# Second pair of keys in later slots, and state sums in four 32-column tiles, in a two-layer kernel (attention-like layer, then a selective scan)

**Profiler page.** One profiled execution on the slowest core, in us unless ns is written; L12 is line 12 of the kernel. 1 busy time (PEld: TensorE's weight loads), 2 busy tenths in 40 slices (PEclk: granted clock), 3 DMA queues, 4 the chain that ended last, 5 costly groups with the idle time before them and its releaser, 6 DMA issues. The chain is left out here.

```text
span 20220.1 us, 192448 instructions
## 1 busy us (share of the span) xinstructions
PE 16360.2 (81%) x48256; PEld 5408.6 (27%) x48256; DVE 16085.7 (80%) x14598; ACT 10072.0 (50%) x15215; POOL 11954.9 (59%) x5892
## 2 busy tenths in 40 slices
PE   8788878888788887888788887888878888677766
PEld 5222222222222222222222222222222222111112
DVE  0688878888788887888788887888878888888864
ACT  1455545555455554555455554555545554555531
POOL 0566656666566665666566665666656665666630
PEclk8777777777777777777777777777777777666665
DMA  3222222222222222322222222222222222222235
GB/s 116 97 103 103 103 91 103 103 103 104 91 103 105 104 105 91 106 106 105 92 103 103 103 103 91 103 103 103 103 91 103 103 103 88 80 80 80 79 119 199
DMA packets 802567, 2060.18 MB, mean 102 GB/s; under 512 B 123837, under 2 KB 124835, under 8 KB 784852
## 3 DMA queue, kind: packets, MB, share of 16 engines
q1 hardware_dynamic: 793108, 1990.35, 28.4%
q10 hardware_dynamic: 9216, 67.11, 0.8%
HBM read 1636.69 MB, written 420.55 MB: 102 GB/s over the span
## 5 line engine op out<-in xcount | busy, mean ns | idle before, releaser
L1100 POOL TENSOR_TENSOR weighted<-h_mem,c_sb 128x1024 f32<-128x1024 f32 x4096 | 8920.8, 2184 | 3195.2 <-DVE h_mem L980 3195.2
L980 DVE TENSOR_TENSOR_SCAN h_mem<-decay_mem,h_mem,banks 128x512 f32<-128x512 f32 x8192 | 10044.4, 1268 | 305.1 <-ACT decay_mem L747 156.9
L510 PE MATMUL banks<-weighted,pick 128*64 128x512 f32 x16384 | 5929.9, 822 | 1743.0 <-POOL weighted L1100 1716.4
L747 ACT ACTIVATE decay_mem<-spread_mem,A 128x512 f32<-128x512 f32 x8192 | 5343.2, 713 | 2581.2 <-DVE h_mem L980 2489.1
L972 DVE TENSOR_TENSOR banks<-spread_mem,banks 128x1024 f32<-128x1024 f32 x4096 | 5028.1, 1228 | 579.1 <-DMA spread_mem<-u_scr 472.5
L1112 POOL TENSOR_TENSOR sp_c<-sp_c,sp_e 128x1024 f32<-128x1024 f32 x256 | 604.4, 2361 | 3697.1 <-ACT sp_c L731 3697.1
L510 PEld LDWEIGHTS banks<-weighted,pick 128*64 128x64 f32 x16384 | 1394.2, 176 | 4768.2 <-issue 2503.7
L418 PE MATMUL banks<-windows_mem,w_taps 128*32 128x512 f32 (+3 forms) x12288 | 2315.9, 577 | 0.0
L898 DVE TENSOR_TENSOR keys<-banks,bk_b 128x32 f32<-128x32 f32 x512 | 96.5, 188 | 2360.8 <-ACT x_t L668 2360.8
L754 ACT ACTIVATE c_sb<-banks 128x512 f32<-128x512 f32 x1024 | 603.5, 589 | 2519.3 <-PE banks L499 2360.7
L499 PE MATMUL banks<-dbl,onehot 32*128 32x512 f32 x2048 | 1618.8, 880 | 12.1 <-ACT dt L720 12.1
(11 more groups left out here) (117 smaller groups left out, 13015.9 us busy)
## 6 DMA issues: line engine op xcount, KB each, us to landing
spread_mem<-dt_scr SPq DMA_DIRECT2D x1024, 512.0 KB, 4.7
spread_mem<-u_scr SPq DMA_DIRECT2D x1024, 512.0 KB, 6.3
windows_mem<-in_x SPq DMA_DIRECT2D x256, 1792.0 KB, 9.9
dt_scr<-dt SPq DMA_DIRECT2D x256, 512.0 KB, 2.7
u_scr<-u SPq DMA_DIRECT2D x256, 512.0 KB, 5.2
xr_scr<-xr SPq DMA_DIRECT2D x256, 256.0 KB, 2.0
spread_mem<-xr_scr SPq DMA_DIRECT2D x64, 1024.0 KB
out<-h_mem ACTq DMA_DIRECT2D x64, 1024.0 KB, 9.4
```

The costliest lines, as they stand in the source:

```text
L510: last = nc.tensor.matmul(y_ps[h][64 * k:64 * k + 64, :], pick[:, i, :], weighted[:, (2 * m + k) % WRING, i, :], start=g == 0 and i == 0, ...
L747: last = nc.scalar.activation(decay[:, n % DRING, i, :], dt4[:, p, i, :], ACT.Exp, scale=A[:, g, 2 * p + i:2 * p + i + 1])
L980: nc.vector.tensor_tensor_scan(states(par, n)[:, i, :], decay[:, n % DRING, i, :], unit_ps[:, i, :], states(1 - par, n)[:, i, CH - 1:CH], ...
L1100: nc.gpsimd.tensor_tensor(weighted[:, n % WRING, :, :], states(par, n), c_sb[:, g % 2, None, :].broadcast_to([128, 2, CH]), ALU.mult).then ...
```

**Starting point.**

| what | value |
|---|---|
| time, median of 3 runs | 20222.86 us (20221.9 to 20225.01) |
| the profiled execution's own time, and its span | 20221.96 us, 20220.1 us |
| TensorE busy (weight loads apart) | 16360.2 us, 81% |
| VectorE busy | 16085.7 us, 80% |
| GpSimd busy | 11954.9 us, 59% |
| ScalarE busy | 10072.0 us, 50% |
| mean granted TensorE clock | 0.757 of full speed |

**Reference program.**

```
# layer 0, for each of 8 images x of 128 channels x 128 x 128 (N = 16384 pixels)
x_q = concat of four branches: relu(bn(conv)): one 1x1, three 3x3 dilated by 6, 12, 18, 32 channels each
Q, K, V = 1x1 convolutions of x_q, x, x                  # 16, 16, 128 channels
Qn, Kn  = Q, K divided by their norm over the 16 channels
tailor  = 1 / (N + Qn . (sum over pixels of Kn + 1e-6))
out     = gamma * (sum of V + Qn . (Kn V^T)) * tailor
# layer 1, over all 8 * N pixels of out as one sequence
xm, z   = split(xf @ in_proj.T)                          # 256 inner channels
xm      = silu(causal 4-tap depthwise conv of xm)
dtr, B, C = split(xm @ x_proj.T)                         # 8, 16 and 16 columns
dt      = softplus(dtr @ dt_proj.T + bias)
h_t     = exp(dt_t A) h_(t-1) + dt_t B_t xm_t            # 256 channels x 16 states
y       = (h . C + D xm) * silu(z)
out     = leaky(batchnorm(y @ out_proj.T)) + input of layer 1
```

**Change tried.** The second pair's matmul moves from slot 4 to 5, its copy on ScalarE from 4 to 6, its take on VectorE from 5 to 7. GpSimd's squares move from slot 6 to 9, VectorE's reduction of them from 7 to 9, ScalarE's norms from 8 to 10, GpSimd's normalization from 10 to 11, TensorE's key sums from 12 to 13, VectorE's addition of the sums from 13 to 14, TensorE's queries from 14 to 15. In each slot the piece keeps its place in the list. The inner channels are reordered on the host in all weights that have them, so that the two tiles of a slot hold channels whose sums go to separate groups of 32 partitions: the four matmuls of a sum each write 32 partitions of their own, where before two wrote each group of 64 and were accumulated. dt and u are stored to scratch in four transfers each in place of one, to undo the order.

```diff
-        pick = sb("pick", [128, 2, 64])
+        pick = sb("pick", [128, 32])
...
+            def store_rates(scr, rates, stored):
+                for k in range(2):
+                    for i in range(2):
+                        at = scr[64 * k + i:64 * k + i + 1, :]
+                        first = 64 * k + 32 * i
+                        sync.dma_start(bass.AP(at.tensor, at.offset, [[2 * CH, 32], [128 * CH, HALVES], [1, CH]]),
+                                       rates[first:first + 32, :, :]).then_inc(stored, 16)
             def store_dt(f):
                 sync.wait_ge(s["dt_ready"], after(f))
-                sync.dma_start(dt_scr.rearrange("(h p) t -> p h t", h=HALVES), dt[:, :, :]).then_inc(dt_stored, 16)
-                sync.wait_ge(dt_stored, f * 16 + 32)
+                store_rates(dt_scr, dt, dt_stored)
+                sync.wait_ge(dt_stored, f * 64 + 80)
...
-                for i in range(2):
-                    for k in range(2):
-                        last = nc.tensor.matmul(y_ps[h][64 * k:64 * k + 64, :], pick[:, i, :],
-                                                weighted[:, (2 * m + k) % WRING, i, :], start=g == 0 and i == 0,
-                                                stop=g == GROUPS - 1 and i == 1)
+                for k in range(2):
+                    for i in range(2):
+                        first = 64 * k + 32 * i
+                        last = nc.tensor.matmul(y_ps[h][first:first + 32, :], pick[:, :],
+                                                weighted[:, (2 * m + k) % WRING, i, :], start=g == 0,
+                                                stop=g == GROUPS - 1)
...
-                        if layer0 and n in (0, 4):
-                            keys_and_xt(c, (c - par) * 8 + 16, par, n // 4)
+                        if layer0 and n in (0, 5):
+                            keys_and_xt(c, (c - par) * 8 + 16, par, n // 5)
...
-                        if layer0 and n == 12:
+                        if layer0 and n == 13:
                             key_sums(c)
-                        if layer0 and n == 14:
+                        if layer0 and n == 15:
                             queries(c)
...
-                        if layer0 and n in (0, 4):
-                            take_xt(c, n // 4)
+                        if layer0 and n in (0, 6):
+                            take_xt(c, n // 6)
...
-                        if layer0 and n == 8:
+                        if layer0 and n == 10:
                             key_norms(c)
...
-                            if n in (1, 5):
-                                take_keys(c, n // 4)
-                            if n == 7:
+                            if n in (1, 7):
+                                take_keys(c, n // 6)
+                            if n == 9:
                                 reduce_keys(c)
-                            if n == 13:
+                            if n == 14:
                                 add_sums(c)
...
-                        if layer0 and n == 6:
+                        if layer0 and n == 9:
                             key_squares(c)
-                        if layer0 and n == 10:
+                        if layer0 and n == 11:
                             normalize_keys(c)
...
-    pick = np.repeat(np.eye(64, dtype=np.float32).reshape(32, 2, 64), GS, 0)
+    pick = np.repeat(np.eye(32, dtype=np.float32), GS, 0)
+    order = np.arange(DI).reshape(HALVES, 2, 32, 2).transpose(0, 1, 3, 2).reshape(DI)
+    for name, axis in (("conv_w", 0), ("conv_b", 0), ("x_proj_w", 1), ("dt_proj_w", 0), ("dt_proj_b", 0), ("D", 0),
+                       ("out_proj_w", 1)):
+        a[f"m_{name}"] = a[f"m_{name}"].take(order, axis)
+    a["m_in_proj_w"] = a["m_in_proj_w"].take(np.concatenate([order, DI + order]), 0)
```

More of the change, by code:

```diff
@@ L219, in _ @@
             loads = bn + [
-                (ident[:, :], t["ident"]), (onehot[:, :, :], t["onehot"]), (pick[:, :, :], t["pick"]), (w_taps[:, :, :], t["w_taps"]),
+                (ident[:, :], t["ident"]), (onehot[:, :, :], t["onehot"]), (pick[:, :], t["pick"]), (w_taps[:, :, :], t["w_taps"]),
                 (w_mid[:, :], t["w_mid"]), (wq[:, :], t["wq"]), (xk_rhs[:, 0:128], t["ident"]),
@@ L263, in store_u @@
                 sync.wait_ge(s["u_ready"], after(f))
-                sync.dma_start(u_scr.rearrange("(h p) t -> p h t", h=HALVES), u[:, :, :]).then_inc(u_stored, 16)
-                sync.wait_ge(u_stored, f * 16 + 32)
+                store_rates(u_scr, u, u_stored)
+                sync.wait_ge(u_stored, f * 64 + 80)
                 sync.sem_inc(u_kept, 1)
@@ L716, in softplus_take @@
                 act.wait_ge(s["sp_err"], after(f - 1))
-                act.wait_ge(dt_stored, f * 16 + 16)
+                act.wait_ge(dt_stored, f * 64 + 16)
                 act.wait_ge(s["dtm_done"], after(f * 2 + h))
@@ L1129, in input_rate @@
                 pool.wait_ge(s["x_ready"], after(f * 2 + 1))
-                pool.wait_ge(u_stored, f * 16 + 16)
+                pool.wait_ge(u_stored, f * 64 + 16)
                 nc.gpsimd.tensor_tensor(u[:, :, :], dt[:, :, :], xm[:, par, :, :], ALU.mult) \
@@ L1198 @@
     onehot = onehot.reshape(BC, 2 * GROUPS, 128)
-    pick = np.repeat(np.eye(64, dtype=np.float32).reshape(32, 2, 64), GS, 0)
+    pick = np.repeat(np.eye(32, dtype=np.float32), GS, 0)
[4 more added lines that the diff above has]
+    a["m_in_proj_w"] = a["m_in_proj_w"].take(np.concatenate([order, DI + order]), 0)
+    halves = lambda v: np.ascontiguousarray(v.reshape(HALVES, 128).T)
     xp = a["m_x_proj_w"]
     bc = xp[RANK:].T
-    halves = lambda v: np.ascontiguousarray(v.reshape(HALVES, 128).T)
     arrays = {
```

**Predicted.** VectorE was taken to bound each of 224 chunks at 71.9 us. Net loss 3.2 - 1.3 = 1.9 us in 217 chunks, 412 us, less perhaps 30 us in the last image: 20,600 us predicted, range 20,400 to 20,830.

**Outcome.** New time over old: 1.026, so slower.

The changed kernel takes 20749.5 us (median, 20741.58 to 20750.51) against 20222.47 us for the kernel before beside it: a ratio of 1.026, 95% interval 1.0242 to 1.0277. It is slower, by 527 us.

What follows compares the result with a forecast made beforehand.

Steps and rivals of the forecast that it cites:

- Slower, through the squares: VectorE's slot 10 begins 3.2 us later, waiting for squares behind GpSimd's ninth product; slower by over 0.2%: chance 0.81.
- The stop at the second keys shrinks to about 5 us: VectorE's wait at slot 7, 9.8 us a chunk, falls to about 5 us, as the scan still needs ScalarE's decay.
- The faster sums give back 1.3 us a chunk: On TensorE, four tiles side by side halve a 3.66 us sum; the rate projection starts 0.7 to 1.8 us sooner.
- The last image gives back 30 us: The last image, which has no keys, may become 30 us shorter.
- The split stores have slack: The stores of dt and u, split in four, have slack; no size given.
- The other side, the chain at full clock: Lighter sums let TensorE's chain lose 4.4 us, slot 10 begins 1.2 us earlier; near 19,870 us; faster by over 0.2%: 0.14.

**Why the prediction was right, and where its terms were off.**

The main cause of the measured outcome: GpSimd's squares of the keys were moved behind its ninth product of states by C in a chunk, which stands behind the three softplus steps and the product for u in GpSimd's list, and VectorE, the engine that bounds a chunk, now waits for them ahead of slot 10, the eleventh of the chunk's sixteen. With only the squares put two slots earlier, the changed kernel took 19888.42 us instead of 20749.5, and VectorE's wait for them fell from 827.5 to 15.4 us.

**Slower, through the squares: it held.** The forecast read from the trace of before that GpSimd would end its ninth product 3.2 us behind the point where VectorE began slot 10, and charged that to each of 217 chunks. Between the kernel with the sums and stores changed alone and the changed kernel, which differ in the slots, the seven images that carry keys became 711.8 us longer (16428.2 to 17140.0 us): 3.3 us a chunk, with slot 10 beginning 51.91 us after slot 0 in place of 48.65 (medians over all chunks of those images but the first and last of each). With the later slots alone, and the sums as before, those images took 721.2 us more, again 3.3 us a chunk, but there the agreement is partly luck: slot 10 began only 2.3 us later, since GpSimd's softplus work started 0.9 us sooner, and another 0.9 us were lost behind slot 10, about half of it to a longer wait for the queries, which the forecast had not priced.

**The stop at the second keys shrinks to about 5 us: mis-sized.** In the chunk read, two stops took its place, 4.0 us for the decays behind the softplus chain and 4.8 us for the batch statistics, 8.8 us against 9.8. The forecast saw the first, and its 5 us did not enter its sum. It overlooked that in slot 7 the statistics stand ahead of the keys in VectorE's list, and that they need a copy that ScalarE makes only after its last softplus step, which in turn waits for GpSimd. The slip cost the sum nothing, because whatever comes ahead of the squares is hidden by the wait for them: with the statistics moved one slot later, about 1010 us of that stop went away in the seven images with keys, and they became only 13.7 us shorter.

**The faster sums give back 1.3 us a chunk: mis-sized.** Measured were 148.9 / 217 = 0.69 us with the sums and stores changed alone. The sum over states itself nearly halved at each clock: the eight matmuls that the trace shows for one took 3.67 us and, in stretches near full clock, 1.94 us before; 1.94 us and 1.06 us after. The Trainium skill, TensorEngine Tiling (Array Packing), section Overview, gives up to 2 times for a dimension of up to 64 and up to 4 times for one of up to 32. The trace comes close to that factor of two between them (1.89 and 1.83). But TensorE's granted clock was lower: in the 13 us with the projections that lead to the softplus it fell from 0.61 to 0.52, and the first gate projection there took 2.07 us instead of 1.13, 0.94 us lost. And the sum that the forecast read as 3.66 us of delay had run in part between the matmuls of the projection ahead of it: from the start of that projection to the rate projection behind the sum it took 6.23 us before and 5.41 after, so the lighter sum saved 0.8 us there. The rate projection, forecast to start 0.7 to 1.8 us sooner after slot 0, thus started 0.1 us later (23.07 us against 22.95); the second rate projection, in a stretch of 0.79, then ran faster, and GpSimd's softplus work began 0.6 us sooner in all.

**The last image gives back 30 us: it held.** All behind the seven images became 34 us shorter. The forecast gave no working for the number; the sums and stores account for it, as that part became 37 us shorter with them alone and 3 us shorter with the later slots alone.

**The split stores have slack: nothing speaks against it.** VectorE's wait for the spread u was 472.5 us before and 475.0 us after. Stores alone were not tried.

**The sum.** The forecast had 412 us more in the images with keys and 30 us less behind them. Measured in the profiled executions: 562.9 more and 34 less. The difference is the term of the sums: 3.3 - 0.7 = 2.6 us a chunk net (562.9 / 217 = 2.6) instead of 1.9. So the kernel took 20749.5 us, above the 20,600 forecast.

**The other side, the chain at full clock: it fell.** The forecast gave a way to about 19,870 us by a clock that rises when the sums get lighter. (Its 1.2 us in each of 217 chunks and 30 us behind them give about 19,930; the other 60 us had no working.) The clock went the other way. Over the seven images it was 0.78 before and 0.68 after, 0.67 with the sums and stores changed alone and 0.80 with the slots alone. The Trainium skill, TensorE: Matmul & The Clock Gate, Part 1, calls the throttled state the default that activity releases. The runs agree in direction, with the lighter sums in each kernel that has the lower clock. The lower clock is not the cause of the loss all the same: the fastest kernel measured, the changed one with its squares put two slots earlier, took 19888.42 us with 0.70 over those images.

**What to carry to other kernels.**

Moving a piece to a later slot moves it behind everything that stands ahead of that slot on its own engine, so read where each engine really is at that moment, not where the slots say it should be. VectorE had ended slot 9 before GpSimd began its ninth product, and a piece of 0.30 us there stopped the bounding engine for 3.6 us. And a stop is worth its length only if no later wait in the same period ends at a time that does not depend on it: taking about 1010 us of stops away ahead of such a wait gave 13.7 us.

**What the runs showed that I had not expected.**

Halving the time of one group of matmuls went with a lower granted clock of TensorE over the whole period, whatever the stops were: kernels with the old sums had 0.78 and 0.80 over the seven images, those with the new ones 0.67 to 0.70. The stores were split and the channels reordered in every kernel with the new sums, so the sums are the likely cause and not one shown by itself. The share of busy time does not tell these kernels apart: TensorE was busy 76% of those images in the changed kernel, at 0.68, and 76% with the later slots alone, at 0.80.

One gate projection of 512 columns took 1.13 us before and 2.07 us after in the same place of the chunk. The granted clock there was 0.98 from 6095 to 6097 before and 0.50 from 6060.40 to 6062.40 after, the two levels of 2.4 and 1.2 GHz:

```profile
...
6095.95 1.13 PE L472 MATMUL banks<-g,w_xz 68*128 68x512 f32 x2 [2.69 <-ACT xm L698]
...
```

The ends of the two chunks differ in the same way. Before, TensorE was busy without a gap for the 20 us from 6130 to 6150, at a clock of 0.97:

```profile
...
6130.00:6150.00 20.00, 20.00 (x93) 6.38 (x94) 19.64 (x18) 8.72 (x16) 16.93 (x10) 0.97 0.55 183
...
```

After, it was busy for 18.33 us of the last 22.4 us of the chunk, with a gap of 3.63 us ahead of one sum, at 0.69: the clock was 1.00 from 6101.5 to 6106.5, ahead of that gap, and 0.50 from 6111.2 to 6124, behind it. So some of what the faster sums saved was paid for by other matmuls.
